# A two-layer decoder kernel: first loads reordered, output projection over two banks, copies moved to ScalarE, and the softmax maxima subtracted in bf16 parts

**Profiler page.** How to read it: one execution, slowest core, us unless ns; L and a number is a source line. 1 busy time by engine, 2 the same in 40 slices (tenths; PEclk the granted TensorE clock), 3 DMA queues, 4 the chain that set the end, 5 groups by cost and what they waited for, 6 DMA issues and landing times.

```text
span 3540.8 us, 115935 instructions
## 1 busy us (share of the span) xinstructions
PE 3000.2 (85%) x50377; PEld 2391.6 (68%) x50377; DVE 2421.2 (68%) x6249; ACT 1391.6 (39%) x3032; POOL 838.8 (24%) x637
## 2 busy tenths in 40 slices
PE   0687888788787788878888898999999999999997
PEld 0475666566566666666667777787777777777776
DVE  0648686777765656656666666777877777777775
ACT  0233333333333333323244454454455445544443
POOL 0323333433332223322311111111221122112210
PEclk9987888878887878888898999999999999999998
DMA  9800000000111211111022222200000000000000
GB/s 288 236 7 19 11 14 13 16 13 14 49 46 47 58 53 46 43 52 31 19 63 61 58 57 63 63 17 14 14 9 12 14 13 10 12 14 14 10 9 6
DMA packets 231264, 142.68 MB, mean 40 GB/s; under 512 B 25181, under 2 KB 217440, under 8 KB 230760
## 3 DMA queue, kind: packets, MB, share of 16 engines
q1 hardware_dynamic: 151112, 88.19, 8.9%
q10 hardware_dynamic: 75552, 38.67, 3.7%
q0 software_dynamic: 4096, 8.40, 0.8%
HBM read 78.55 MB, written 56.38 MB: 38 GB/s over the span
## 4 chain that ended last, share of the span: by engine, by line
PE 54%; DVE 22%; SPq 8%; DMA 6%; issue 5%; ACT 4%; POOL 0%; DVEq 0%; POOLq 0%
PE ps L1226 6%; PE ps L1323 6%; PE ps L1378 6%; DMA tb<-in_e_b 4%; PE ps L1369 3%; PE ps L1343 3%; PE ps L1328 3%; DVE smax L1019 2%; PE ps L1394 2%; DMA bucket<-tx 2%; PE ps L1247 2%; PE ps L1188 2%; PE ps L1255 2%; PE ps L1129 2%; PE ps L1210 2%
## 5 line engine op out<-in xcount | busy, mean ns | idle before, releaser
L617 POOL TENSOR_TENSOR big<-kT,qmask 128x1024 f32<-128x1024 f32 x96 | 182.3, 1899 | 1207.7 <-ACT kT L689 1082.0
L1226 PEld LDWEIGHTS ps<-vz,big 64*64 64x64 f32 x12288 | 249.1, 169 | 61.5 <-issue 58.9
L1226 PE MATMUL ps<-vz,big 64*64 64x9 f32 x12288 | 258.9, 221 | 23.0 <-issue 16.6
L883 DVE TENSOR_REDUCE smax<-ps 128x32 f32<-128x2048 f32 x96 | 219.0, 2284 | 51.7 <-PE ps L1163 38.2
L1394 PE MATMUL ps<-g_w,big 128*128 128x128 f32 x2048 | 246.9, 283 | 0.0
L1394 PEld LDWEIGHTS ps<-g_w,big 128*128 128x128 f32 x2048 | 240.8, 198 | 4.3 <-issue 0.9
L1378 PE MATMUL ps<-xT,g_w 128*128 128x256 f32 x1024 | 242.7, 385 | 0.0
L707 ACT ACTIVATE big<-ps 128x1024 f32<-128x1024 f32 x192 | 185.9, 1020 | 129.6 <-PE ps L1210 128.9
L631 POOL TENSOR_TENSOR big<-big,dmask 128x512 f32<-128x512 f32 x96 | 100.2, 1044 | 558.0 <-ACT big L702 557.8
L746 ACT ACTIVATE big<-ps,cols 128x256 f32<-128x256 f32 x512 | 205.6, 478 | 26.1 <-PE ps L1378 23.3
L1378 PEld LDWEIGHTS ps<-xT,g_w 128*128 128x128 f32 x1024 | 187.9, 191 | 25.7 <-issue 3.6
(11 more groups left out here) (239 smaller groups left out, 7153.3 us busy)
## 6 DMA issues: line engine op xcount, KB each, us to landing
tw<-in_e_w SPq DMA_DIRECT2D x156, 256.0 KB, 3.1
bucket<-zeros ACTq DMA_DIRECT2D x2, 18880.0 KB, 109.1
tx<-bucket SPq DMA_DIRECT2D x78, 64.0 KB, 1.9
tb<-in_e_b SPq DMA_DIRECT2D x78, 64.0 KB, 3.2
bucket<-tx SPq DMA_DIRECT2D x78, 64.0 KB, 1.6
xb<-in_x SPq DMA_DIRECT2D x32, 128.0 KB
big<-in_ctxT SPq DMA_DIRECT2D x32, 128.0 KB, 2.1
x_kept<-xa SPq DMA_DIRECT2D x32, 128.0 KB, 1.8
```

Source lines behind the costliest of these rows:

```text
L617: done(pool.tensor_tensor(kexp[u], kT[u][:].unsqueeze(1).broadcast_to((P, QUAD, UT)), mask, ALU.mult), "kexp")
L883: done(dve.tensor_reduce(smax[u][:].rearrange("p (j x) -> p j x", j=4)[:, :, 0:8], sc, AX.X, ALU.max), "smax")
L1226: m = mm(bank(b + bb)[S * h:S * (h + 1), f], probs[u][r, t, S * (2 * c + h):S * (2 * c + h + 1)], vz[u][r, t, 2 * c + h, :], start=True, s ...
```

**Old kernel.**

| | before |
|---|---|
| runs (us) | 3528.72, 3529.3, 3531.51 |
| median (us) | 3529.3 |
| profiled execution (us) | 3542.53 |
| its span (us) | 3540.8 |
| TensorE matmul busy | 3000.2 us, 85% |
| VectorE busy | 2421.2 us, 68% |
| ScalarE busy | 1391.6 us, 39% |
| GpSimd busy | 838.8 us, 24% |
| mean granted TensorE clock | 0.899 |

**Reference program.**

```python
def attention(q, k, v, Wo):              # 16 heads of 8
    logits = einsum('bhqd,bhkd->bhqk', q, k) / sqrt(8)
    # attention 0 adds 0.1 * einsum('bqhn,bkhn->bhqk', softmax(q Whq), softmax(k Whk))
    # attention 2 adds a bias of relative position and a causal mask, per head and (q, k)
    p = softmax(logits, axis=-1)
    return einsum('bhqk,bkhd->bqhd', p, v).reshape(B, S, D) @ Wo

x = ln(x + attention_0(x) + mlp(...))
x = ln(x + cross_attention_1(x, ctx))
x = ln(x + top1_experts(x))              # 8 experts, tokens sorted into buckets
x = ln(x + attention_2(x))
x = ln(x + cross_attention_w(x, ctx))    # 16 heads of 64, own norm with gain and offset
x = ln(x + top2_experts(x))              # 4 experts, all computed
```

**Patch.**

1. Loads: the output-projection weights are no longer loaded by 48 small transfers ahead of the inputs, but regrouped by six transfers between arrays in HBM and then six loads. The first four loads of x are issued ahead of them; weights of stage b are loaded just ahead of it. The clearing of the buckets is issued after two short copies on ScalarE, with longer contiguous rows.
2. `out`: its two tiles go to two banks, and matmuls of both halves of a pair alternate between them.
3. The copies `vz`, `kbT` and `wk` go from VectorE to ScalarE; the sums with the rows `xbo`, `cbo` and `lnx_b` go to GpSimd; the norm `L_X` is done in four operations.
4. In `scores` of attention 2 the bias is no longer put into PSUM by TensorE (eight matmul passes of 512 columns per unit) but added by VectorE, ahead of the reduction.
5. VectorE splits each maximum into three bf16 parts in rows 0 to 7, 8 to 15 and 16 to 23 of each group, and `shift` multiplies 24 rows of bf16 instead of 8 rows of float32.
6. The strings `ORDER` and `BANKS` are new.

```diff
-    "kexp": ("proj", 1, "pool"), "qexp": ("proj", 1, "pool"), "vz": ("projv", 1, "dve"),
+    "kexp": ("proj", 1, "pool"), "qexp": ("proj", 1, "pool"), "vz": ("projv", 1, "act"),
-        minus = sb("minus", [P, TU, S])
+        minus = sb("minus", [P, TU, S], BF16)
+        split = slots("split", [P, 2, 4, 8], BF16)
-        spread = part(4096, 4608, "p (i t) -> p i t", i=QUAD)
+        spread = [t[:, 4096:4352].bitcast(BF16).rearrange("p (i t) -> p i t", i=QUAD) for t in big]
...
             for dst, src in loads0:
                 sp.dma_start(dst, src).then_inc(sem["weights0"], 16)
-            sp.wait_ge(sem["setup"], N_SETUP)
-            for dst, src in loads1:
-                sp.dma_start(dst, src).then_inc(sem["weights"], 16)
-            for dst, src in loads:
-                sp.dma_start(dst, src).then_inc(sem["weights"], 16)
...
+            for dst, src in by_half:
+                sp.dma_start(dst, src).then_inc(sem["wo_out"], 16)
+            def later_weights():
+                sp.wait_ge(sem["wo_out"], 16 * len(by_half))
+                for dst, src in loads:
+                    sp.dma_start(dst, src).then_inc(sem["weights"], 16)
...
-            for s, i, job in STEPS_OF["sp"]:
+            for k, (s, i, job) in enumerate(STEPS_OF["sp"]):
+                if k == SLOTS:
+                    later_weights()
+                if (s, i, job) == FIRST_B["sp"]:
+                    weights_of_b()
                 step(At(sp, sem, place, s, i, job), s, i, job)
...
             act.wait_ge(sem["setup"], N_SETUP)
-            for h in range(HALVES):
-                act.dma_start(bucket[h * BUCKET:(h + 1) * BUCKET].rearrange("(t p) d -> p t d", p=P),
-                              zeros[:].unsqueeze(1).to_broadcast((P, BUCKET // P, D))).then_inc(sem["cleared", h], 16)
             act.wait_ge(sem["setup_pe"], 1)
             activate(embT[:, 0:127], bank(0)[:, 0:127], ACT.Copy).then_inc(sem["setup_act"], 1)
             act.wait_ge(sem["setup_pe"], 2)
             activate(tabT[:, 0:127], bank(1)[0:H, 0:127], ACT.Copy).then_inc(sem["setup_act"], 1)
+            for h in range(HALVES):
+                rows_of = bucket[h * BUCKET:(h + 1) * BUCKET].rearrange("(p t) d -> p (t d)", p=P)
+                act.dma_start(rows_of.rearrange("p (k f) -> p k f", f=CLEAR),
+                              cleared[:, 0:CLEAR].unsqueeze(1).to_broadcast((P, BUCKET // P * D // CLEAR, CLEAR)))\
+                   .then_inc(sem["cleared", h], 16)
...
# VectorE, scores
-                    done(dve.tensor_reduce(smax[u][:].rearrange("p (j x) -> p j x", j=4)[:, :, 0:8], sc, AX.X, ALU.max),
-                         "smax")
+                    if i == 2:
+                        with_bias = probs[u].rearrange("p t f -> p (t f)").rearrange("p (j x k) -> p j x k", j=4, k=S)
+                        for t in range(TU):
+                            x = slice(QUAD * t, QUAD * (t + 1))
+                            m = dve.tensor_tensor(with_bias[:, :, x, :], sc[:, :, x, :],
+                                                  bias[:].rearrange("p (j x) k -> p j x k", j=4), ALU.add)
+                        follow(u, m)
+                        sc = with_bias
+                    top, rest, least = (smax[u][:].rearrange("p (j x) -> p j x", j=4)[:, :, 8 * k:8 * (k + 1)] for k in range(3))
+                    follow(u, dve.tensor_reduce(top, sc, AX.X, ALU.max))
+                    follow(u, dve.tensor_copy(split[u][:, 0], top))
+                    dve.tensor_tensor(rest, top, split[u][:, 0], ALU.subtract)
+                    follow(u, dve.tensor_tensor(split[u][:, 1], top, split[u][:, 0], ALU.subtract))
+                    done(dve.tensor_tensor(least, rest, split[u][:, 1], ALU.subtract), "smax")
...
# TensorE, scores, shift and out
-                    if i == 2:
-                        for j in (0, 2, 1, 3):
-                            r = slice(S * (j // 2), S * (j // 2 + 1))
-                            mm(bank(b0 + j).rearrange("p (t f) -> p t f", t=TU), ident2[r, :],
-                               biasQ[r, j % 2, :].unsqueeze(1).broadcast_to((S, TU, QUAD * S)), start=True, stop=False,
-                               skip_group_check=True)
...
-                                r = slice(32 * j, 32 * j + 8)
+                                r = slice(32 * j, 32 * j + 24)
                                 m = mm(bank(b0 + j)[q, 256 * t:256 * (t + 1)], minus[r, t, :],
                                        spread[u][r, :, S * bb:S * (bb + 1)], start=False, stop=True,
                                        skip_group_check=True)
...
-                    b = take(at, 1)
+                    b = take(at, 2)
                     free(at, b, "res")
-                    for t in range(TU):
+                    free(at, b + 1, "res")
+                    for flip_t in range(TU):
                         for h in range(2):
                             for bb in range(2):
+                                t = bb ^ flip_t
                                 r = slice(S * bb, S * (bb + 1))
-                                m = mm(bank(b)[r, tile(t)], aT[u][r, P * t + S * h:P * t + S * (h + 1)],
+                                m = mm(bank(b + t)[r, 0:D], aT[u][r, P * t + S * h:P * t + S * (h + 1)],
                                        wo[i][r, h, :], start=(h == 0), stop=(h == 1))
```

More of the change, by code:

```diff
@@ L34 @@
 BUCKET = E0 * CAP + TILES * P
+CLEAR = max(f for f in range(1, E1 * F + 1) if BUCKET // P * D % f == 0)
 DK = 64
@@ L38 @@
 NEG = -1e30
[L39 removed]
+N_SETUP = 21 + SLOTS
 COLS = ["ln1_g", "ln1_b", "ln2_g", "ln2_b", "mb0", "mb1", "mb2", "mb3", "xbq", "xbk", "xbv",
@@ L84 @@
        "t_out w_q w_k w_v w_scores w_ctx w_out g_hidden g_out",
-    act="stats xT proj hash hashT maxT shift headsT m_hidden choose t_x t_hidden w_q w_v w_shift w_ctx g_hidden",
-    dve="stats norm projv hash b_scale hashT scores pv out m_out choose rank tiles t_hidden t_out mix gateT w_k w_v "
+    act="stats xT proj projv hash hashT maxT shift headsT m_hidden choose t_x t_hidden w_q w_k w_v w_shift w_ctx g_hidden",
+    dve="stats norm hash b_scale scores pv out m_out choose rank tiles t_hidden t_out mix gateT w_v "
         "w_shift w_scale w_ctx w_out g_out",
-    pool="proj b_scale maxT out scatter gather w_scale",
+    pool="norm proj b_scale maxT out scatter gather w_scale w_out",
 )
@@ L96, in takes_part @@
         return i == 0
+    if engine == "pool" and s == "norm":
+        return i in (L_O1, L_O3)
     if s == "w_v":
@@ L215 @@
-WIDTH = dict(scores=4, scoresT=4, w_scores=4, hash=2, hashT=2, pv=2, t_hidden=2, w_ctx=2, g_out=3, shift=0)
+    pe=("00012001122311330223300100120203301012000120120210201012200031201230123123013112323102023133031211323120300320"
+        "02312003303121203010320003311110103001110001101231223322330110002230213110232310230132103112323111012002303012"
+        "31230002312312302001232230213112301013233110102032031121010301102222230333300202302310121323102301321031123231"
+        "11012002303012312300023123123020012322302131123010132331101020320311210103011022222303333002023023101213231023"
+        "01321031123231110120023030123123000231231230200123223021311230101323311010203203112101030110222353342213130154"
+        "15422330011101055401511215020301412324153103500142003254243531511011002323231021023254025323033250402324020532"
+        "30243032123002010445353120132215224151400534023323131015414343210112323402403032134215251013001232504031233142"
+        "30405252203413134025140304201211320101233420301413025052124300250145101353042022302250140510513433232314112351"
+        "34255210241014205125241415040012002514230023103203122020131201223042302412115313010453042320154153533120400131"
+        "53142022422013354131223501031101503231112023204104215513123301243531145242523233212123313230020332023233023210"
+        "31132302120301031331321323120100300300003012111000111111045245451122102450242453533104245225452322222222532454"
+        "54303101534545431325040000453045303333334134354153333541114141115220014124545042421545222522223342453452524354"
+        "35013453301013333330454545342452520450010544450125033344154515021004141425052510404041005151504240420250505212"
+        "12111213515112252222132252505011031030000003230003001323133333333333321111121110110033000203202222022222012311"
+        "03000100000000100113333313301031302302210111211111111211220000020012102013013321222322222222322331111131123213"
+        "12012003233303333333303300222220223032023123110300010000000010011333331330103130230221011121111111121122000002"
+        "00121020130133212223222222223223311111311232131201200323330333333330330022222022303202312311030001000000001001"
+        "13333313301031302302210111211111111211220000020012102013013321222322222222322331111131123213120120032333033333"
+        "33303300222220223032023123110300010000000010011333331330103130230221011121111111121122000002001210201301332122"
```

(106 more changed lines are left out.)

211 lines of the change are left out of this document (91 added, 120 removed).

**Estimate beforehand.** TensorE was taken to bound the kernel once units run, with a load chain ahead: 3529 less 65 (start) less 140 (matmuls) gives 3324 us; predicted 3325 us, range 3250 to 3415 us.

**Effect.** Run time went down by 1.2%.

The changed kernel takes 3490.8 us (median; 3473.9 to 3505.5 over four runs) against 3530.4 us for the kernel before: a ratio of 0.9881, with a 95% interval of 0.9832 to 0.9931. It is faster by 1.2% or 40 us; 3325 us was forecast. The runs of the changed kernel spread over 1%; its profiled execution (3473.9 us) is the fastest of its four, and that of the kernel before (3542.5 us) is slower than any of its runs.

The account below looks back on a forecast made before the run.

Parts of the forecast that it names:

- Some 65 us earlier: Start of the kernel: with the 48 weight loads gone and the others behind x, the first unit comes some 65 us earlier.
- the clearing would compete: Start: the clearing transfers now compete with the first loads, which may take back part of the 65 us.
- The matmuls removed: TensorE: bias matmuls, cheaper shift and two-bank projection together take away 166 us, 140 us of it counted on the path.
- The bias matmuls: TensorE, stage b: the bias matmuls of the maxima disappear, 68.4 us, where TensorE is full.
- not a quarter: Shift on TensorE: one bf16 pass for two half-speed float32 passes leaves about a quarter of 118.6 us, so 88 us go.
- The two-bank projection: Projection on TensorE, its tiles in two banks: gives perhaps 10 us.
- Counting 140 of 166 us of matmul as time: TensorE: 140 of 166 us saved count on the path, since in stage a it has idle time and waits for others.
- VectorE not to take over: VectorE: bias additions and splitting cost about 150 us, moved copies and sums return about 210 us, so it doesn't take over.
- the longer way from maxima to shift: The longer chain from maxima to shift should hide behind the other slots; no size given.

**Why the prediction was wrong.**

**The main cause.** The change's net gain is that of its start; behind the start, the shorter matmuls were paid for on VectorE, whose steps lie, too, on the chain of work and waits that ends last (followed back from the last instruction). With the new start alone and all else as before, the kernel took 3489.7 us, a ratio of 0.9889 to the kernel before, against 0.9881 for the whole change. With the two savings of matmul (the bf16 shift and the bias on VectorE) added to that start and the old order kept, it was slower by 107 us (1.0193). The forecast of 3325 us took 65 us for the start and 140 us for the matmuls.

**The start: near.** "Some 65 us earlier" was 61 us: the first unit's first matmul moved from 107.1 to 45.7 us. That the clearing would compete with it held in another way than meant: ScalarE is held for 29.4 us by issuing it, and the first norms wait for that. Of the 61 us some 40 to 45 us reached the end when the start was changed alone; where the rest went isn't settled. So the term of 65 us was some 20 us too large.

**The matmuls removed: rows nearly right, the engine's time not.** The bias matmuls (68.4 us) went, and the shift fell by 76 us, from 118.6 to 42.6 us (36%, not a quarter), not by 88. The two-bank projection, forecast at 10 us, shows no saving: its matmuls took 113.6 us before and 118.7 us after; it was not run alone. But TensorE's matmul time as a whole fell by 78.5 us and not by 166, from 3000.2 to 2921.7 us, as other rows grew: the two expert layers of the sorted tiles, for one, from 178.6 to 204.2 us. Why they did was not separated.

**Counting 140 of 166 us of matmul as time, with VectorE's added steps hidden: the step that failed.** The prediction expected VectorE not to take over, since its total was to fall by 60 us, and the longer way from maxima to shift to hide behind the other slots. It compared totals: VectorE was 68% busy. But the order inside each engine is fixed, and a unit's steps go from TensorE to VectorE and back; an engine can be less busy than another and still have its steps on the chain. With the new start, the two savings and the old order, 2.9 us more of VectorE per unit of stage b and 1.2 us less of TensorE lengthened the period from 50.4 to 53.9 us, and TensorE's transpose of the maxima, which waits for VectorE's added steps, stood idle for 2.9 us in each unit (57.9 us in 20). In the changed kernel, by parts:

- The bf16 matmuls are worth 54 us (uncertain by 20) when nothing is paid for them: with the split of the maxima left out, the changed kernel has a ratio of 0.9734, with the shift in float32 and no split 0.9887. The four steps of the split, 111 us busy on VectorE, ahead of every transpose of the maxima, took 52 us back (uncertain by 26): with them the ratio is 0.9881. The trace agrees: these steps lie on the chain that ended last for 51 us in stage a and not at all in 20 units of stage b. So they hid behind the other slots in stage b and not in stage a.
- The bias on VectorE is worth 29 us and not 68: put back on TensorE, the ratio is 0.9964. The two additions take 2.35 us of VectorE per unit (75.1 us over 32 units) for the 2.1 us of matmul.

Added up as an estimate, start, bf16 matmuls, split and bias give 70 us less (39, 54 and 29 less, 52 more), and the whole change measured 42 us less by its ratio. The other 28 us against it, uncertain by 26, would stand with what was never run alone: the new order, the banks and the moved copies and sums. That the parts simply add up isn't shown.

**VectorE's total: wrong sign.** It was to lose 60 us and gained 20 (2421 to 2441 us). What was taken off it was near the 210 us forecast, 167.7 us of it in the three copies. But the bias additions and the split cost 186 us (75.1 and 111.1) and not 150; 39 us of the split are 30 of its 384 instructions that were held up beside GpSimd. And two kinds of steps with two SBUF operands, which the change did not touch, became longer, because they now run beside GpSimd: the last sum of stage b from 424 ns to 1974 ns at the median (13.6 to 50.5 us in all), and the fused multiply-adds that mix the expert outputs from 20.4 to 41.8 us. Folding that last sum into the reduction ahead of it brought the ratio from 0.9881 to 0.9799, 29 us (uncertain by 21), and stage b from 49.3 to 48.5 us per unit.

**The new order: not foreseen.** From the last ranking to the 9th unit of stage b the changed kernel takes 655 us against 620. In the trace of every kernel here with the new order and banks this stretch takes 655 to 666 us, in those of the kernel before and of the start alone 620 and 621 us. In the kernel with the old order and the savings it takes 647 us, about what 8 periods longer by 3.5 us explain. The new order packs the expert tiles closer (the last at 2116 us, before at 2322 us), and in that stretch TensorE's waits for the tiles' loads rose from 37.9 to 57.4 us (before, then after):

```profile
PE ps L1298 <- DMA tb<-in_e_b: 37.9, 19, 3.9
```

```profile
PE ps L1343 <- DMA tb<-in_e_b: 57.4, 25, 6.9
```

Over the whole kernel the same waits fell, from 152.7 to 108.8 us, so they moved rather than grew. Whether the order, the banks or the moved copies cause those 35 us was not separated. The same three together make VectorE's added work bearable: the whole change is 107 us faster than the same savings under the old order, with the old banks and nothing moved.

**What to carry to other kernels.**

When work is moved from the busiest engine to one with idle time, price it on the chain of one period: in stage b here, under the old order, 3 us added to an engine 78% busy cost 3.5 us, while 1.2 us taken from one 97% busy gave nothing. Price it in each stage, too: the split lay on the chain in stage a and not in stage b. Try the saving without its price first (the bf16 shift without its split), since that shows at once whether the saving or the price is to be worked on. Before GpSimd gets more work or another place in the order, look which VectorE steps with two SBUF operands, and which casts, will run beside it.

**What the runs showed of the hardware.**

A VectorE addition of two SBUF operands, 128x256 float32, took 424 ns alone and 1974 ns when a GpSimd multiplication of 1.89 us had begun 0.20 us ahead of it; it ended 0.28 us after GpSimd did. A VectorE reduction of one SBUF operand beside such a multiplication wasn't slowed: 2.00 us for two, while those of stage b before the change averaged 1.05 us each. The Trainium skill, in "SBUF — State Buffer", section "Who interferes with whom", states that a VectorE instruction with two SBUF inputs contends with a GpSimd instruction that reads SBUF, and that one with a single SBUF input, outside the two-port modes, does not; the addition and the reduction agree with it.

A VectorE cast of one SBUF operand, float32 to bf16, 128x32, was held up, too: 181 ns at the median and 1836 ns when a GpSimd multiplication of 1.89 us had begun 0.10 us ahead of it.

Issuing the two transfers that clear 38.7 MB held ScalarE's queue for 67.0 us before the change, with rows of 512 bytes, and for 30.1 us after it, with rows of 7.4 KB; the transfers go on behind it (after the change, the two landed 53.7 and 103.2 us after their issue). ScalarE, which issued them, wasn't free meanwhile. ScalarE's queue before, then after:

```profile
6.68 67.02 ACTq L655 DMA_DIRECT2D bucket<-zeros  x2
```

```profile
12.35 30.11 ACTq L694 DMA_DIRECT2D bucket<-g_w  x2
```
